# Decoder layer: the transfers of the row maxima are issued by ScalarE instead of SP

### Which function is being tuned?

```python
kqv = x @ W_kqv.T
k, q, v = jnp.split(kqv, 3, axis=2)
...
q = _rms_norm(q * cos + _rotate_half(q) * sin, q_norm_w)
k = _rms_norm(k * cos + _rotate_half(k) * sin, k_norm_w)
scores = jnp.einsum('bhtd,bhsd->bhts', q, k) / jnp.sqrt(jnp.float32(D))
scores = jnp.where(causal[None, None], -jnp.inf, scores)
att = jax.nn.softmax(scores, axis=-1)
y = jnp.einsum('bhts,bhsd->bhtd', att, v)
...
x = x + _L0_attn_ref(_layernorm(x), ...)
x = x + _L0_xattn_ref(_layernorm(x), ctx_1024, ctx_1024, ctx_1024)
x = x + _L0_ffn_ref(_layernorm(x), ...)
```

### What does the change do?

SP no longer issues the two transfers of a group of maxima; it still waits for the copy, and counts up a semaphore that nobody waits for. ScalarE, behind its own copy, waits until that copy has been written, counts up the same semaphore, and issues both transfers on its own queue, ahead of whatever comes next in its program. What is moved, and which semaphore it raises, stays as it was.

```diff
--- before.py
+++ after.py
@@ -394,9 +394,7 @@
                 for g in range(NG):
 
                     sp.wait_ge(maxT_ready, at(b, NG, g + 1))
-                    for par in range(2):
-                        sp.dma_start(QT[48 + 64 * par:49 + 64 * par, HG * g + par:HG * g + HG:2, :],
-                                     mT[2 * par:2 * par + 2, g % 2, :]).then_inc(max_rows, 16)
+                    sp.sem_inc(passed, 1)
                     if g == 0 and not first:
                         store_x2(b - 1)
                     if g == 1 and not first:
@@ -1038,6 +1036,11 @@
             def maxT(b, g):
                 sc.wait_ge(maxT_done, at(b, NG, g + 1))
                 nc.scalar.copy(mT[:, g % 2, :], half(7)[0:HG, 0:T]).then_inc(maxT_ready, 1)
+                sc.wait_ge(maxT_ready, at(b, NG, g + 1))
+                sc.sem_inc(passed, 1)
+                for par in range(2):
+                    sc.dma_start(QT[48 + 64 * par:49 + 64 * par, HG * g + par:HG * g + HG:2, :],
+                                 mT[2 * par:2 * par + 2, g % 2, :]).then_inc(max_rows, 16)
 
             def exponentials(b, h):
                 g, j = h // HG, h % HG
```

### Where does the old version spend its time?

The page is one execution under the profiler, slowest core; times in us unless marked ns, Lnnn a source line. Parts: engine busy times, 40 slices in busy tenths (PEclk is TensorE's granted clock), DMA queues, the critical chain, the costliest instruction groups (busy, mean ns, idle before and its releaser), DMA issues.

```text
span 1498.3 us, 32658 instructions
## 1 busy us (share of the span) xinstructions
PE 1315.5 (88%) x9538; PEld 887.2 (59%) x9539; DVE 983.9 (66%) x2626; ACT 658.0 (44%) x1213; POOL 670.2 (45%) x1136
## 2 busy tenths in 40 slices
PE   5699898998899988898877998886999999999993
PEld 2245355453454534545435665555888888888883
DVE  5869788687886987868833744444555555555551
ACT  2454664546545465454533565452322322322320
POOL 5262543624426245252432257662545545555551
PEclk9699999999999999999989999998999999999997
DMA  4000301203012021110313354552322232332234
GB/s 150 29 30 1 114 28 43 99 0 112 29 43 71 28 101 41 42 72 0 129 55 128 130 141 120 140 148 66 46 46 46 47 48 46 47 48 46 46 49 126
DMA packets 61774, 102.19 MB, mean 68 GB/s; under 512 B 7711, under 2 KB 51181, under 8 KB 59197
## 3 DMA queue, kind: packets, MB, share of 16 engines
q1 hardware_dynamic: 44685, 80.99, 16.8%
q0 software_dynamic: 17024, 20.53, 9.0%
HBM read 74.30 MB, written 31.60 MB: 71 GB/s over the span
## 4 chain that ended last, share of the span: by engine, by line
PE 65%; issue 9%; DVE 9%; POOL 8%; DMA 4%; ACT 3%; DVEq 0%; SPq 0%; POOLq 0%; ACTq 0%
PE ps L1735 14%; PE ps L1721 14%; PE ps L1491 8%; PE ps L1501 7%; PE ps L1455 5%; POOL slot_dram L1304 4%; DMA work_region<-in_wu 3%; PE ps L1421 3%; PE ps L1443 3%; DVE ps L628 2%; PE ps L1409 2%; PE ps L1654 2%; PE ps L1385 2%; DVE work_region L628 2%; POOL weights_region L1311 2%
## 5 line engine op out<-in xcount | busy, mean ns | idle before, releaser
L1187 ACT ACTIVATE work_region<-ps,bup 128x256 f32<-128x256 f32 x312 | 131.0, 471 | 320.7 <-PE ps L1721 316.4
L628 DVE CUSTOM_DVE_ANT_0 ps<-ps,work_region 128x512 f32<-128x512 f32 (+3 forms) x512 | 234.7, 522 | 15.6 <-PE ps L1421 12.6
L1735 PE MATMUL ps<-weights_region,work_region 128*128 x1872 | 219.3, 273 | 5.0 <-DVE work_region L962 0.5
L1721 PE MATMUL ps<-work_region,weights_region 128*128 128x256 f16 x1872 | 213.2, 274 | 1.1 <-DVE work_region L954 1.1
L1735 PEld LDWEIGHTS ps<-weights_region,work_region 128*128 128x128 f16 x1872 | 176.9, 98 | 38.7 <-issue 17.4
L1721 PEld LDWEIGHTS ps<-work_region,weights_region 128*128 x1872 | 184.4, 99 | 23.7 <-issue 1.3
L1048 ACT ACTIVATE weights_region<-ps 128x512 f32<-128x512 f32 (+1 forms) x256 | 166.6, 700 | 65.5 <-PE ps L1443 61.9
L1250 POOL TENSOR_SCALAR_AFFINE_SELECT weights_region<-weights_region 128x128 f32<-128x128 f32 x512 | 138.9, 300 | 120.6 <-ACT weights_region L1048 117.9
L1350 POOL DMA_INDIRECT res_dram<-work_region,g_dest x78 | 134.8, 1728 | 82.0 <-DVE work_region L976 64.4
L1209 POOL TENSOR_TENSOR rstd<-mv,minus_half 128x1 f32<-128x1 f32 x64 | 37.8, 591 | 279.9 <-DVE mv L534 279.9
L1421 PE MATMUL ps<-weights_region 128*128 128x512 f16 (+3 forms) x512 | 117.4, 318 | 33.9 <-DVE work_region L628 31.6
(11 more groups left out here) (157 smaller groups left out, 2059.2 us busy)
## 6 DMA issues: line engine op xcount, KB each, us to landing
work_region<-in_x SPq DMA_DIRECT2D x16, 512.0 KB, 3.5
weights_region<-in_ctx SPq DMA_DIRECT2D x8, 1024.0 KB, 5.7
weights_region<-in_ctxT SPq DMA_DIRECT2D x8, 1024.0 KB, 7.7
work_region<-in_wu SPq DMA_DIRECT2D x8, 1024.0 KB, 7.3
work_region<-in_wd SPq DMA_DIRECT2D x8, 1024.0 KB, 9.2
work_region<-in_xT SPq DMA_DIRECT2D x8, 512.0 KB, 4.3
x_dram<-work_region SPq DMA_DIRECT2D x8, 512.0 KB, 2.9
xh_dram<-work_region SPq DMA_DIRECT2D x8, 512.0 KB, 2.9
```

What stands on the lines that cost most here:

```text
L628: ins = nc.vector.tensor_tensor_reduce(ps[:, 3 + r, c:c + w], ps[:, 3 + r, c:c + w], mask[:, T - w:T], 1.0, -BIG, ALU.add, ALU.max, mx[:, ...
L1187: nc.scalar.activation(m_gelu[:, q % 2, f % 2, :], ps[:, q, (f % 2) * MB:(f % 2 + 1) * MB], ACT.Gelu, bias=bup[:, bass.ds(e, 1), f:f + 1]. ...
L1721: ins = nc.tensor.matmul(ps[:, f // 2, (f % 2) * MB:(f % 2 + 1) * MB], weights[:, 0, w, bass.ds(e, 1), c:c + P].rearrange("p o n -> p (o n)"),
L1735: ins = nc.tensor.matmul(ps[:, 4 + u, i * C:(i + 1) * C], a[:, f, i * P:(i + 1) * P], weights[:, 1, w, bass.ds(e, 1), f * C:(f + 1) * C].r ...
```

### How fast was the old version?

| what | value |
|---|---|
| time, median of 3 runs | 1492.63 us (1490.01 to 1493.17) |
| the profiled execution: its own time | 1500.02 us |
| its span in the profile | 1498.3 us |
| PE busy (matmul) | 1315.5 us, 88% |
| DVE busy | 983.9 us, 66% |
| ACT busy | 658.0 us, 44% |
| POOL busy | 670.2 us, 45% |
| chain that ended last | PE 65%, issue 9%, DVE 9%, POOL 8%, DMA 4%, ACT 3% |

### Faster or slower?

The edit cost 3.1% of the run time.

The changed kernel took 1538.2 us (median of 4 runs, 1535.22 to 1541.79) against 1492.4 us: 1.0311 times as long, 95% interval 1.0284 to 1.0337, so slower by 3.1%. The profiled execution of the changed kernel took 1537.0 us, span 1535.3 us; that of before, at 1500.02 us, was above its own median and above each of its timed runs (1493.17 us at most), so the two traces differ by 37.0 us and not by the 45.8 us of the medians.

The account below looks back on a forecast made before the run. TensorE and VectorE were taken to bound the attention heads, ScalarE only where busy back to back. About 1.0 us in each of 8 batches, 7 us taken, on about 1492.5 gave 1499.5 us, range 1493.5 to 1507.

Parts of the forecast that it names:

- the sum: Over the kernel, 8 batches times about 1.0 us behind the second group is 8 us lost, of which 7 is taken.
- The step that failed: On SP's side: SP picked the maxima up at once, rows land before they are wanted, so little is won.
- ScalarE's stall behind the second group: Behind the second group's copy, gapless exponentials can't absorb about 1.2 us; it reaches TensorE as about 1.0 us, then VectorE.
- the other three stalls: Behind the first, third and last groups, ScalarE's waits of 4.53, 2.67 and 1.51 us absorb about 1.2 us each.
- The opposite case of the forecast: ScalarE's queue issues in a small part of SP's time; time stays about 1492.5 us (chance within 0.2%: 0.22).

### Why was the prediction wrong?

The forecast was a loss of 0.5%, 1499.5 us and at most 1507. The loss was 3.1%, 1538.2 us. The direction was right; the main cause stood in the sum at nothing.

**The main cause: small urgent transfers now go out among bulk loads, and land too late.** SP's order had put the 2 KB transfers of maxima ahead of its next loads. With the issues moved to ScalarE, SP no longer spends 1.2 us on them after each copy and issues its loads at once. Behind the last group of heads two loads of 1 MB are issued between 0.1 and 0.6 us after ScalarE begins, and TensorE could use the maxima only 4.6 to 5.3 us behind the end of their issues, after the first of the loads had landed; its matmuls waited 19.4 us in all for these transfers, and not at all before. With SP made to wait until the maxima had landed, ScalarE still issuing all of them, the kernel took 1504.8 us instead of 1538.2: 33 us, about three quarters of the loss of 46, came back, and the wait fell to 0.3 us. From the other side, with all issues on SP as before, putting the two loads ahead of the last group's maxima alone made the kernel 3.0% slower (1541.0 us), with 33.0 us of such waits. The Trainium skill, "DMA: Bandwidth & Descriptors", section "Issuing engines are not separate DMA queues", says that transfers started by different engines end up on the same 16 DMA engines and interleave. The trace agrees: maxima on ScalarE's queue were late behind loads on SP's, while the DMA share stood at 1.06, with all 16 engines busy.

**The step that failed** was the sentence that SP picks the maxima up at once, that the rows land before they are wanted, and that little is to be won there. The sum put that side at nothing, and the runs put it at about 33 us lost. The sentence was true of the kernel before, and it was taken to hold after the change. It asked only what could be won on SP's side, and not what a freed SP would do sooner. How little room there was could be read in the old trace: behind the last group SP's issues ended at 272.04 and its first load went out at 272.24, and TensorE began the transposed scores of the group at 274.14, 2.1 us later.

**ScalarE's stall behind the second group was right in place and too small in size.** The forecast had an issue of 0.57 us on ScalarE as on SP; measured were 576 ns, and ScalarE stood still for 1.32 us for two. It had that stall reach TensorE as about 1.0 us in each batch. In the trace it cost about 2 us: the time from ScalarE's copy of the second group's maxima to that of the third's grew by 16.3 us over 8 batches. Two things were missed. Behind the maxima ScalarE has another copy, for which the gate's matmuls wait 1.15 us, and these stand ahead of the transposed scores on TensorE, which began 1.3 us later behind the copy than before. And after TensorE had been half idle, it was granted only 0.50 of its clock for some 3 us, in which the next four matmuls took 1.27 us instead of 0.74. With the second group's transfers alone issued by SP again, and SP still waiting for every group's maxima, this stretch was again 61.3 us over the 8 batches, as before the change. The time gained by that step, from 1504.8 to 1498.6 us, is less than the 17 us by which the stretch shrank, since the stretch from the last group's copy to the next batch's first copy was 8.4 us longer in that trace. A fall of the granted clock to 0.50 late in the batch goes with it: in the traces of the four kernels whose maxima came in time, the kernel before among them, that stretch took 66.5 to 66.9 us where the fall began 68 to 71 us behind the batch's first copy, and 65.1 or 65.2 us where it began earlier or there was none, in all 28 batches. No run moved that fall alone, so that it is the reason is not shown.

**That the other three stalls are absorbed was right, nearly.** With ScalarE issuing for those three groups alone and SP's loads held, the kernel took 1498.6 us, 0.3% (0.15 to 0.45) above the kernel before. The time from the first group's copy to the second's, and from the third's to the fourth's, hardly grew (85.9 against 85.5 us over the 8 batches, and 76.5 against 76.5).

**ScalarE's blocked time alone is not the explanation**, though its arithmetic fits: 32 groups times some 1.4 us (1.32 to 1.40 us each in the timelines) are 45 us, and 45.8 us were lost. Holding SP's loads until the maxima have landed leaves all 32 stalls in place and takes away three quarters of the loss.

**The opposite case of the forecast**, that issuing on ScalarE costs a small part of SP's time, did not come about for these transfers: an issue took 576 ns on ScalarE and 566 ns on SP. The Trainium skill, "DMA: Bandwidth & Descriptors", section "Issuing engines are not separate DMA queues", says that the time to initiate a transfer is usually small beside the transfer itself. For these 2 KB transfers the measurement differs: the two issues took 1.17 us together, and with no load in the way the maxima had landed 1.4 us later.

The first batch shows the main cause once more: behind its first group, where SP's load of the next batch's input goes out at the same moment, 2.7 us were lost and TensorE waited 2.5 us for the maxima; with SP's loads held 0.5 us were lost there.

Not settled: behind the last batch, from the shared expert's first matmul to the end, the six traces took 678.5 to 685.9 us, the longest that of the kernel before, though no edit moves anything there. What one pair of traces says of the sizes is uncertain by some microseconds for that reason.

### What carries over to other kernels?

An engine that issues transfers in program order also ranks them: whatever moves a small, urgent transfer to another queue lets the bulk loads behind it go out sooner, so look first at what that engine issues next, and where the transfer must move, hold those loads until it has landed. Here none of the orders was faster than that of the kernel before. Price an issue on a compute engine at its measured length, and follow everything that stands behind it in that engine's order, not only the operation that looks critical. Where the arithmetic of one cause fits the total, still take that cause away alone: here a blocked time of 45 us matched a loss of 46 and explained about a quarter of it.

### What did the runs show of the hardware that was not expected?

- An issue of a 2 KB transfer from ScalarE took 576 ns (median) when it went into a row of SBUF and 230 ns when the same source went into DRAM.
- With two loads of 1 MB issued on SP's queue at the same time, two transfers of 2 KB on ScalarE's queue were usable only 4.6 to 5.3 us behind the end of their issues; with the loads held it was 1.4 us at most.
- A stall of ScalarE of 1.32 us was followed by about 3 us of TensorE at 0.50 of its clock, in 7 of 8 batches; a stall of 0.73 us at the same place left the clock at 1.00.
